# The last attention of a batch and the first of the next, alternating step by step

### Which function is being tuned?

```python
# layer 0: self-attention, x is (128, 256): 128 channels, 256 positions, heads of 64
h = Wqkv @ z + Winj @ u                      # other weights for positions 0-127 and 128-255
q, k, v = split(h)                           # 1024 rows each
p = softmax((q + r_w_bias)^T k / 8)          # 16 heads, 256 x 256
x = layernorm_over_channels(Wo @ (p v) + bo + z)
# layer 1: 128 latents x; keys are [ctx, x], 256 of them, heads of 16, a mask on ctx
x = mlp(rmsnorm(attn(x, [ctx, x]) @ out_w + out_b + x)) + x
# layer 2: keys are ctx, 128 of them, heads of 16
h = attn(layernorm(x), ctx) @ cproj_w + cproj_b + x
x = h + mlp(layernorm(h))                    # 256 -> 1024 -> 256, gelu
# layer 3: x is (128 channels, 256 positions), heads of 8, 256 keys, a mask on positions
mean = softmax(q^T k / sqrt(8)) v ;  ex2 = softmax(...) (v * v)
out = (instance_norm(x) * sqrt(relu(ex2 - mean^2)) + mean) * mask
```

### Which lines change?

Layer 3 of batch b and layer 0 of batch b+1 become one sequence (BOTH) of 16 steps that mostly alternate; layer 0 of batch 0 and layer 3 of batch 7 still run alone. The entry of the next layer 0 (cast, four units of maxima, step (0, 0)) stands inside the second MLP. The transposed maxima of layers 0 and 3 are copied by VectorE, not ScalarE, with a semaphore of their own. The exponentials of layer 0 are one ScalarE instruction over both SC banks, as those of layer 3 were. The sums of layer 3 gather in GP banks (u0, u1), no longer in PV. The reciprocals of the denominators (rec0) lie in xb, no longer in U3. The end of batch b (moments, instance norm, square root, store) is done during layer 1 of batch b+1, later than before, with a small exponential behind the square root (warm); the loads of the next batch's inputs are issued earlier, behind the MLP weights. The casts of the next layer 0 lie between layer 2 and the MLP's second half. GpSimd's pair additions are queued behind the masked copy xm.

```diff
+ALONE = {0: ([], (1, 2)), 1: ([1], (2, 0)), 2: ([], (2, 2)), 3: ([2], (3, 0)), 4: ([], (3, 2)), 5: ([3], None),
+         6: ([], None), 7: ([], None)}
...
+ENTRY = [(3, 0, 0), (3, 0, 2), (3, 0, "T"), (3, 1, 0)]
+EARLY = [(0, 0, 0), (0, 0, 2), (0, 0, "T"), (0, 1, 0)]
+BOTH = [(0, 0, [], []), (0, 1, [], []), (3, 0, [], []), (0, 2, [], [(3, 1, 2)]), (3, 1, [(3, 1, "T")], [(0, 2, 0)]),
+        (0, 3, [], [(0, 2, 2)]), (3, 2, [(0, 2, "T")], [(3, 2, 0)]), (0, 4, [], [(3, 2, 2)]),
+        (3, 3, [(3, 2, "T")], [(0, 3, 0)]), (0, 5, [], [(0, 3, 2)]), (3, 4, [(0, 3, "T")], [(3, 3, 0)]),
+        (0, 6, [], [(3, 3, 2)]), (3, 5, [(3, 3, "T")], [(0, 0, "B")]), (0, 7, [], [(0, 1, "B")]),
+        (3, 6, [], []), (3, 7, [], [])]
+FIRST = alone(0)
+FIRST[6][3].append((0, 0, "B"))
+FIRST[7][3].append((0, 1, "B"))
+LAST3 = alone(3)
...
+        def pr_taken(eng, n, count):
+            wait(eng, pv_done, n - 4 + count)
+            if n >= 4 and SC_SEQ[n - 4][1] == 0:
+                b, _, u = SC_SEQ[n - 4]
+                eng.wait_ge(ps_ready, 7 * b + min(u // 2 + 1, 7))
+                if u // 2 == 7:
+                    eng.wait_ge(den_done, 4 * b + 4)
...
+            def load_z(b):
+                for s in (s_Q0, s_K0, s_V0):
+                    sp.wait_ge(s, 4 * b)
+                sp.dma_start(zP[:], z_in[b]).then_inc(ld_proj, 16)
+                sp.dma_start(uP[:], ctx_in[b]).then_inc(ld_proj, 16)
+            def body(b):
+                sp.wait_ge(s_x1, b + 1)
+                load_mlp(w2a, w2b)
                 if not is_first(b):
                     store_batch(b - 1)
-
-                sp.wait_ge(s_x1, b + 1)
-                load_mlp(w2a, w2b)
                 if not is_last(b):
                     sp.wait_ge(s_x3, b + 1)
                     load_mlp(w1a, w1b)
+                    load_inputs(b + 1)
+                    if b + 2 < B:
+                        load_z(b + 2)
...
+                name = f"u{g // 2}"
+                bank = GP[o.at(name)[0]]
+                pe.wait_ge(p_ready, n + 2)
+                if k == 0:
+                    pe.wait_ge(s_V3, b + 1)
+                if g % 2 == 0 and kc == 0:
+                    pe.wait_ge(*o.bank_taken(name))
...
+            def mixed(b, steps, make):
+                mix = mix_of(b)
+                both = 0 <= b < B - 1
+                def unit(L, g, u):
+                    if u == "B":
+                        spread_out(b + 1, g)
+                    else:
+                        make[L](g, u)
+                for i in steps:
+                    L, k, middle, end = mix[i]
+                    if (L, k) == (3, 0):
+                        if both:
+                            unit(0, 1, "T")
+                        for name in ENTRY[:2]:
+                            unit(*name)
+                        if both:
+                            project("qp3", order_of(b), b + 1)
+                        unit(*ENTRY[2])
+                    if L == 0:
+                        scores0(b + 1, k)
+                        if k in (3, 7):
+                            denominators(b + 1, k // 2 - 1)
+                    else:
+                        scores3(b, k)
+                    for name in middle:
+                        unit(*name)
+                    if i:
+                        before, at = mix[i - 1][:2]
+                        if before == 0:
+                            pv0(b + 1, at)
+                        else:
+                            pv3(b, at)
+                        if both and (before, at) == (0, 7):
+                            denominators(b + 1, 3)
+                    if L == 0 and k == 4:
+                        denominators(b + 1, 1)
+                    if (L, k) == (3, 0):
+                        unit(*ENTRY[3])
+                    for name in end:
+                        unit(*name)
+            def mix_end(b):
+                if b == B - 1:
+                    pv3(b, 7)
+                    return
+                if b < 0:
+                    pv0(0, 7)
+                    denominators(0, 3)
+                for c in range(4):
+                    out_chunk(b + 1, c)
+                if b >= 0:
+                    pv3(b, 7)
+                elif B > 1:
+                    project("kp0", order_of(b + 1), b + 2)
+                for m in (2, 3):
+                    spread_out(b + 1, m)
+                for c in range(4, 8):
+                    out_chunk(b + 1, c)
+                if 0 <= b < B - 2:
+                    project("kp0", order_of(b + 1), b + 2)
...
-                attention0(b, o, maxima0(b), lambda: fill("kp0"))
...
+                make = {3: maxima_pass(b, 3, None, b3row[:], [(s_K3b, b + 1)])}
+                if not is_last(b):
+                    make[0] = maxima0(b + 1)
+                    make[0](0, 0)
...
+                if not is_last(b):
+                    make[0](0, 2)
                 mlp_in("n0", (s_oT, 3 * b + 3), (ld_mlp, 64 * b + 64))
+                if not is_last(b):
+                    make[0](0, "T")
                 mlp_in("n1")
                 fill("vp3")
+                if not is_last(b):
+                    make[0](1, 0)
+                    mixed(b, [0], make)
                 mlp_out("w4", 1)
+                if not is_last(b):
+                    make[0](1, 2)
                 g, full = begin("q3", (s_x3, b + 1))
                 pe.matmul(g[:, 0:D], W3[:, 0, :], x3[:], start=True, stop=True).then_inc(full, 1)
-                make = maxima_pass(b, 3, None, b3row[:], [(s_K3b, b + 1)])
-                make0 = None if is_last(b) else maxima0(b + 1)
-
-                def beside(n):
-
-                    if make0:
-                        for unit in early_maxima(n):
-                            make0(*unit)
-                attention3(b, make, lambda: fill("qp3"), beside)
+                mixed(b, range(8) if is_last(b) else range(1, 16), make)
+                mix_end(b)
...
+            def sums(b, i):
+                act.wait_ge(pv_done, SC_AT[b, 3, 8 * i + 7] + 1)
+                wait(act, st_u3, 32 * b)
+                act.activation(U3[:, 2 * i:2 * i + 2, :].rearrange("p g i -> p (g i)"),
+                               GP[order_of(b).at(f"u{i}")[0]][:], ACT.Copy).then_inc(s_U3, 1)
...
+            def mixed(b, steps):
+                mix = mix_of(b)
+                for i in steps:
+                    L, k, middle, end = mix[i]
+                    n = SC_AT[b + (L == 0), L, 2 * k]
+                    if (L, k) == (0, 1) and b >= 0 or i == 0 and L == 3:
+                        queries3(b, [(Q3, 0), (Q3, 1)])
+                    if b < 0 and k == 0:
+                        cast(0, 0, 2)
+                    act.wait_ge(sc_full, n + 2)
+                    pr_taken(act, n, 2)
+                    if L == 0:
+                        act.activation(Pr[:, n % 4:n % 4 + 2, :], SCP[:], ACT.Exp, scale=0.125).then_inc(p_ready, 2)
+                    else:
+                        act.activation(Pr[:, n % 4:n % 4 + 2, :], SCP[:], ACT.Exp, bias=bcol[:, 3 + k % 2:4 + k % 2],
+                                       scale=8.0 ** -0.5).then_inc(p_ready, 2)
+                    if (L, k) == (0, 1) and b >= 0 or i == 0 and L == 3:
+                        queries3(b, [(Q3b, 2), (Q3b, 3), (Q3, 2), (Q3, 3)])
+                    if L == 0 and k == 1:
+                        cast(b + 1, 0, 2 if b >= 0 else 3)
+                    if L == 0 and k == 2 and b >= 0:
+                        cast(b + 1, 0, 3)
+                    if L == 0 and k in (2, 4, 6):
+                        evacuate(b + 1, k // 2 - 1)
+                    if L == 3 and k == 4:
+                        sums(b, 0)
+                    if L == 3 and k == 6 and b < B - 1:
+                        evacuate(b + 1, 3)
...
+                if L in (0, 3):
+                    n = MX_AT[b, L, g, u]
+                    c = u if u == "T" else u // 2
+                    dst_T, dst = (nmT3, nm3) if L else (nmT0, nm0)
+                    if u == "T":
+                        dve.wait_ge(mx_full[n % 2], n // 2 + 1)
+                        dve.tensor_copy(dst_T[:, g % 2, :], MX[n % 2][:].bitcast(BF16)[:, 0:D])\
+                            .then_inc(nmT03_ready, 1)
...
+            def mixed(b, steps):
+                mix = mix_of(b)
+                def unit(L, g, u):
+                    if u == "B":
+                        quotient0(b + 1, g)
+                    else:
+                        maxima(b + (L == 0), L, g, u)
+                for i in steps:
+                    L, k, middle, end = mix[i]
+                    if (L, k) == (3, 0):
+                        if b < B - 1:
+                            unit(0, 1, "T")
+                        for name in ENTRY:
+                            unit(*name)
+                        if b < B - 1:
+                            project("qp3", order_of(b))
+                    for name in middle:
+                        unit(*name)
```

(93 more changed lines are left out.)

494 lines of the change are left out of this document (207 added, 287 removed), and 2 rows, old and new, of the table TAKEN.

### Where does the old version spend its time?

The page is one execution under the profiler, slowest core; times in us unless marked ns, Lnnn a source line. Parts: engine busy times, 40 slices in busy tenths (PEclk is TensorE's granted clock), DMA queues, the critical chain, the costliest instruction groups (busy, mean ns, idle before and its releaser), DMA issues. The chain is left out here.

```text
span 1368.3 us, 20220 instructions
## 1 busy us (share of the span) xinstructions
PE 1092.4 (80%) x7904; PEld 672.1 (49%) x7904; DVE 608.9 (45%) x1199; ACT 523.8 (38%) x984; POOL 230.4 (17%) x355
## 2 busy tenths in 40 slices
PE   7898768986799777997779977898678986788663
PEld 5466525564265543664346643456435565255331
DVE  1454433554345544445344453454533554345531
ACT  2433344432534335433354334533244432534232
POOL 0300004200042101320023100411004210042102
PEclk9899899998999989999899999899989998899777
DMA  9101100011100111001110101101100011100100
GB/s 381 37 1 62 62 24 26 1 66 62 40 9 5 62 61 48 1 7 60 65 45 1 66 26 51 35 1 66 62 24 25 1 66 62 40 1 5 62 0 31
DMA packets 26781, 59.94 MB, mean 44 GB/s; under 512 B 8120, under 2 KB 18752, under 8 KB 21824
## 3 DMA queue, kind: packets, MB, share of 16 engines
q1 hardware_dynamic: 26688, 58.65, 11.6%
HBM read 53.39 MB, written 5.24 MB: 43 GB/s over the span
## 5 line engine op out<-in xcount | busy, mean ns | idle before, releaser
L1250 DVE TENSOR_REDUCE nm<-MX 128x2 bf16<-128x512 f32 x256 | 165.8, 693 | 272.1 <-PE MX L540 154.3
L1553 POOL TENSOR_TENSOR Psum<-Pr 128x512 f32<-128x512 f32 x56 | 70.9, 1267 | 443.5 <-ACT Pr L1037 443.5
L1057 ACT ACTIVATE Pr<-SC,bcol 128x1024 f32<-128x1024 f32 x64 | 71.3, 1114 | 128.1 <-PE SC L731 78.7
L503 PE MATMUL GP<-zP,W 128*128 128x128 f32 x512 | 109.2, 298 | 7.0 <-DMA W<-w 7.0
L1037 ACT ACTIVATE Pr<-SC 128x512 f32<-128x512 f32 x128 | 69.5, 595 | 101.9 <-PE SC L624 101.9
L505 PE MATMUL GP<-uP,W 128*128 128x128 f32 x512 | 106.9, 293 | 0.0
L780 PE MATMUL SC<-work,K 128*128 128x512 f32 x192 | 104.3, 625 | 0.0
L1072 ACT ACTIVATE Pr<-SC,bcol 128x512 f32<-128x512 f32 x96 | 66.0, 687 | 92.0 <-PE SC L780 91.9
L503 PEld LDWEIGHTS GP<-zP,W 128*128 128x128 f32 x512 | 86.7, 209 | 10.2 <-issue 8.5
L505 PEld LDWEIGHTS GP<-uP,W 128*128 128x128 f32 x512 | 85.8, 210 | 0.0
L1261 DVE TENSOR_REDUCE nm<-MX 128x2 bf16<-128x512 f32 (+1 forms) x96 | 63.8, 687 | 39.3 <-PE MX L579 38.9
(11 more groups left out here) (184 smaller groups left out, 1904.0 us busy)
## 6 DMA issues: line engine op xcount, KB each, us to landing
WA<-w1a SPq DMA_DIRECT2D x8, 1024.0 KB, 4.8
WB<-w1b SPq DMA_DIRECT2D x8, 1024.0 KB, 6.9
WA<-w2a SPq DMA_DIRECT2D x8, 1024.0 KB, 4.8
WB<-w2b SPq DMA_DIRECT2D x8, 1024.0 KB, 6.9
W<-w SPq DMA_DIRECT2D x6, 1024.0 KB, 10.0
scratch<-U SPq DMA_DIRECT2D x16, 256.0 KB, 2.0
C<-scratch SPq DMA_DIRECT2D x96, 32.0 KB
zP<-z_in SPq DMA_DIRECT2D x8, 128.0 KB, 4.1
```

The lines of the kernel that those rows point to most:

```text
L503: pe.matmul(dst, W0[:, piece, 2 * s, at:at + P], zP[:, s * P:s * P + P], start=True, stop=False)
L1057: act.activation(Pr[:, n % 4:n % 4 + 2, :], SCP[:], ACT.Exp, bias=bcol[:, 3 + k % 2:4 + k % 2], scale=8.0 ** -0.5).then_inc(p_ready, 2)
L1250: dve.tensor_reduce((nm3 if L else nm0)[:, g % 2, :, c:c + 1], MX[n % 2][:].rearrange("p (a k) -> p a k", a=2), AX_X, ALU.max, negate=True ...
L1553: pool.tensor_tensor(Psum[:, c % 4, :].rearrange("p (a l) -> p a l", l=D), two[:, :, 0:D], two[:, :, D:2 * D], ALU.add)\
```

### How fast was the old version?

| | |
|---|---|
| median of 3 runs | 1366.5 us (1365.23 to 1368.79) |
| the profiled execution's own time | 1370.17 us |
| its span | 1368.3 us |
| TensorE matmul busy | 1092.4 us (80%) |
| VectorE busy | 608.9 us (45%) |
| ScalarE busy | 523.8 us (38%) |
| GpSimd busy | 230.4 us (17%) |
| mean granted TensorE clock | 0.926 of full speed |

### What was predicted before the run?

Bound by waiting inside one attention, with TensorE busiest but not full: seam 6.5, start 3 and moved step 3 us make 12.5, less 1 is 11.5 us, seven times, 80 us: 1286 us, between 1252 and 1325.

### Faster or slower?

Faster: a run takes 10.0% less time than it did.

The changed kernel takes 1229.8 us (1228.3 to 1232.5, four runs) against 1366.3 us before (a fourth run is in it, beside the three of the table): the ratio is 0.9001, with a 95% interval from 0.8981 to 0.9021. That is 136 us less.

The account below looks back on a forecast made before the run.

Parts of the forecast that it names:

- the seam: From the last attention to the next batch's first: exponentials 6.43 and 5.80 us apart; alternation should take some 6.5 us above normal pace.
- the rest of the change: Single exponential for both banks, copies in VectorE's queue, x0 waiting for the store of the sums: 1 us taken off the gain.
- The sum: Gain per boundary: 12.5 us less 1 us, so 11.5 us, seven times, 80 us.
- the tail: No term of its own in the gain; named only in the slower case, as 13 us of entry and tail together.
- The step moved into the MLP: One step of the first attention goes into the MLP, with 5.6 us of free TensorE there: 3 us gained.
- The entry of layer 3: The 10 us stretch at the start of the attentions: alternation should take part of it, perhaps 3 us.
- The pace apart from the seam: A step in full flow takes 2.55 us (1.44 idle, 1.11 busy) or 2.88 us.
- The floor: 54.8 us of TensorE work less some 3 moved, at 90% busy: about 58 us against 72, a saving of 14 us.
- a higher clock: Granted clock only 0.84 to 0.94 in these stretches; a higher one could add to the gain, with no size given.
- at most half busy: From x3 to the end of the next batch's first attention, VectorE and ScalarE were said to be this at most.
- The prediction's way to a slower time: Alternating steps share score and maxima banks: 15 steps at 4.4 us, 79 us instead of 72, 1415 us; chance of slower 0.08.

### Why the prediction had the right side and was too small

**The main cause.** In the kernel before, TensorE waited up to 2.5 us behind transposes in the two large attentions: the next maxima needed the bank of the transposed rows, the copy out of it stood in ScalarE's queue behind exponentials, casts and moments, and the scores stood behind those maxima in TensorE's queue. Over the whole kernel TensorE idled 59.7 us for this copy, and 6.9 us after the change. The change takes this wait away in several ways at once. Putting the scores first inside a step, with ScalarE's copy behind the step's exponentials, alone in the kernel before, gave 1288.4 us against 1367.3 us, so 79 us, where the whole change gave 136. The copies by VectorE alone gave 1315.6 us, 52 us. The moments and the rest of the batch's end in layer 1 alone gave 13 us. These overlap: together with the single exponential and the other small parts, without alternation and early entry, they gave 87 us (1283.0 us against 1370.4 us); the single exponential and the small parts were not tried alone. The alternation brings the rest: the changed kernel with its steps in sequence took 1283.8 us, 54 us more than with the alternation. And it makes the order inside a step needless: with the old order put back, it took 1227.3 us instead of 1229.8, no longer by either's interval.

**Right in size, with the wrong reason: the seam.** The prediction saw that TensorE was not full, and took 6.5 us above the normal pace for the seam between the two attentions, where the exponentials lay 6.4 and 5.8 us apart. At the new pace of 2.89 us these two intervals are indeed 6.45 us shorter. But it credited the alternation, and put the rest of the change at a cost of 1 us per boundary. With the steps in sequence and the entry of the next attention in its old place, that rest made the two intervals 4.7 and 2.5 us, so 5.1 of the 6.45 us; the new order alone, in the kernel before, made them 4.6 and 2.6 us. The diff shows the transpose and the maxima moved behind the scores, and the trace shows the maxima waiting for ScalarE's copy; the prediction went through neither. This step of the mechanism failed: the waits went for the most part by the order and the copies, and the rest of the change, without the alternation, gave 85 us instead of costing 7.

**The term that was missing most: the tail.** The sum ended at the last exponentials, and the stretches that it was read from ended 8 us short of x0, the output of layer 0. From the last exponentials to x0 it took 12.2 us before and 7.3 us after, 4.9 us per boundary, since denominators, reciprocal and output chunks run beside the last two steps of layer 3. Without alternation it was 12.1 us. With the last step of layer 0 behind those of layer 3 it was 11.6 us; the time rose by only 12 us in all, as the steps ahead of it ended sooner.

**Terms mis-sized.** The step moved into the MLP was taken for 3 us, and one step less at 2.89 us is that. The entry of layer 3, from its queries in bfloat16 to its first exponentials, was taken for 3 us: it is 2.4 us shorter (10.6 instead of 13.0 at the boundary followed here) and a second step of layer 0 fits into it, 5.3 us in all. The pace apart from the seam was taken as unchanged at 2.55 and 2.88 us, two short intervals; its mean was 3.06 us before, with intervals of 4.75 and 4.37 us behind transposes, and 2.89 us after, 2.2 us over 13 intervals. With the seam, the step and the tail this makes 6.45 + 2.9 + 5.3 + 2.2 + 4.9 = 21.8 us where the prediction had 12.5 us.

**The costs.** The prediction took 1 us off for the single exponential, VectorE's copies and the wait for the store. The measured loss is 2.9 us per boundary, elsewhere. The end of the batch costs layer 1 0.5 us (16.8 to 17.3 us, also in the kernel before with that part alone). The way from x0 to the first exponentials of layer 1 is 0.6 us longer (14.7 to 15.3 us); a projection of the following batch (kp0) now stands behind the last output chunks, and in the three kernels tried with it between them, as in the kernel before, the way took 14.5 us. Another 0.35 us lie between the MLP and layer 3's queries. The second MLP is 1.4 us longer (16.0 to 17.4 us). It is 17.8 us with the entry taken out but its casts left in, and 16.5 us with steps in sequence and both out, so the casts are the likelier reason; that was not tried alone. And VectorE's copies are no cost: with ScalarE copying, the changed kernel took 17 us more. The Trainium skill says in "PSUM — Partial Sum Buffer", section "Engine vs sequencer instructions", that ScalarE's queue is strict first in, first out; the trace agrees: at the seam the copy started 2.2 us behind the transpose, right after the last of the moments.

**The floor was no floor.** The prediction took 54.8 us of busy TensorE as fixed work, divided by 90%, and found that the floor agreed with its sum. Busy time stretches with the clock: the four score matmuls of a layer 3 step took 1.95 us where the granted clock was 0.50 and 1.04 us where it was 1.00. With fewer gaps the whole kernel's matmuls were busy 1047.5 us instead of 1092.4 us. The prediction said that a higher clock could add to the gain, and gave that no number. It also called ScalarE at most half busy; at the seam it was busy 16.32 of 31 us, which changes nothing here.

**Not foreseen: how much the place of the entry matters.** With the alternation, putting the whole entry of layer 0 (four units of maxima and a step) behind the MLP cost 86 us, 12 us per boundary: the two entries then run one after the other through the same two banks, at a granted clock of 0.72. With the steps in sequence its place made no difference (1283.0 and 1283.8 us).

**The other way round.** The prediction's way to a slower time, two chains that inherit each other's waits, did not come: the mixed steps took 2.89 us on average, not 4.4.

### What carries over to other kernels?

Before merging two chains, look at one step and ask which instruction in the busiest queue waits, and which of those behind it could go first: here that reordering alone gave more than half of what the merge and all its companions gave. A small copy that frees a bank belongs to the engine whose queue is empty at that moment. When several parts of a change attack the same wait, undo or add one at a time from both ends: one alone was worth 79 us in the kernel before and nothing in the kernel after.

### What did the hardware show that I had not expected?

A wait can cost more than its own length. Behind the 2.49 us gap at the seam the eight score matmuls took 1.95 us instead of 1.04 us, at a granted clock of 0.51, and a stretch of 24 us with the two entries in a row had a granted clock of 0.72, against 1.00 in the steps behind it; 1.00 is the 2.4 GHz level, and a lower reading is a mix of it with 1.2 GHz. The reordering by itself raised the clock of two stretches of 31 us in layers 3 and 0 from 0.89 and 0.94 to 1.00. It made the profiled execution 82.8 us shorter: 45.6 us of that is less idle time of TensorE, and 37.2 us is less busy time for the same 7904 matmuls. Over the whole change it was 95.4 us less idle and 44.9 us less busy. In the changed kernel the same entry of layer 3 took 9.15 us at some boundaries and 10.5 to 10.8 us at others, with a granted clock of 1.00 in a short one and 0.81 in a long one.
